# Masked query heads of a 16-head attention: one half moved to ScalarE, with new orders in phase 1

**Trace summary.** How to read it: one execution, slowest core, us unless ns; L and a number is a source line. 1 busy time by engine, 2 the same in 40 slices (tenths; PEclk the granted TensorE clock), 3 DMA queues, 4 the chain that set the end, 5 groups by cost and what they waited for, 6 DMA issues and landing times.

```text
span 1541.8 us, 19555 instructions
## 1 busy us (share of the span) xinstructions
PE 1316.4 (85%) x6744; PEld 960.6 (62%) x6744; DVE 1119.3 (73%) x2692; ACT 556.5 (36%) x1343; POOL 336.8 (22%) x288
## 2 busy tenths in 40 slices
PE   3589986898768987799779999998979797978998
PEld 2246653565445754376668888887464646567887
DVE  6897678776788677968477777777565647467776
ACT  1254453363444642364322322322424241412222
POOL 0121012011111001210345454460010101045451
PEclk9799998999999998899889999998999999979999
DMA  9500000000000000000371111110000000001100
GB/s 299 179 8 1 1 1 1 8 0 1 1 0 8 1 1 0 1 1 1 79 191 41 51 42 50 51 46 6 4 4 4 4 4 4 1 1 51 51 20 27
DMA packets 59381, 48.03 MB, mean 31 GB/s; under 512 B 6896, under 2 KB 56464, under 8 KB 58672
## 3 DMA queue, kind: packets, MB, share of 16 engines
q1 hardware_dynamic: 59312, 47.15, 10.4%
HBM read 46.09 MB, written 1.05 MB: 31 GB/s over the span
## 4 chain that ended last, share of the span: by engine, by line
PE 73%; DVE 18%; ACT 5%; issue 2%; POOL 1%; DMA 1%; SPq 0%; DVEq 0%; ACTq 0%; POOLq 0%
PE bank L659 54%; PE bank L835 7%; PE bank L997 4%; ACT pairs L1064 2%; PE bank L820 2%; PE bank L990 1%; DVE pairs L546 1%; PE bank L785 1%; PE bank L684 1%; DVE pairs L1341 1%; DVE pairs L1334 1%; DVE pairs L1335 1%; PE bank L976 1%; DVE pairs L1497 1%; DVE pairs L1512 1%
## 5 line engine op out<-in xcount | busy, mean ns | idle before, releaser
L659 PE MATMUL bank<-parts 128*128 128x512 f32 (+1 forms) x2400 | 428.3, 341 | 20.4 <-DVE arena L1686 11.9
L659 PEld LDWEIGHTS bank<-parts 128*128 128x128 f32 x2400 | 375.7, 193 | 72.8 <-DVE arena L1686 12.8
L594 POOL TENSOR_TENSOR pairs<-pairs,neg_half 128x1 f32<-128x1 f32 x104 | 60.2, 578 | 846.5 <-DVE pairs L1342 846.5
L659 PE MATMUL bank<-arena,pairs 128*128 128x512 f32 (+3 forms) x640 | 221.8, 493 | 24.4 <-ACT pairs L1064 16.5
L1064 ACT ACTIVATE pairs<-bank 128x512 f32<-128x512 f32 (+4 forms) x272 | 144.0, 553 | 259.0 <-PE bank L659 67.4
L659 PE MATMUL bank<-pairs 128*128 128x128 f32 (+1 forms) x704 | 171.6, 386 | 32.5 <-DVE pairs L546 20.4
L1718 DVE SCALAR_TENSOR_TENSOR x_sb<-bank,arena,x_sb 128x256 f32<-128x256 f32 x400 | 165.8, 476 | 20.8 <-PE bank L659 19.4
L659 PEld LDWEIGHTS bank<-arena,pairs 128*128 128x128 f32 (+1 forms) x640 | 110.8, 181 | 108.7 <-issue 67.8
L659 PEld LDWEIGHTS bank<-pairs 128*128 128x128 f32 x704 | 99.5, 202 | 69.5 <-issue 53.4
L562 POOL TENSOR_TENSOR parts<-arena,ones 128x768 fp32r<-128x768 f32 x50 | 93.2, 1865 | 200.5 <-PE bank L659 192.7
L1211 ACT ACTIVATE pairs<-bank 128x512 f32<-128x512 f32 x100 | 59.9, 599 | 195.8 <-PE bank L659 195.8
(11 more groups left out here) (175 smaller groups left out, 1649.0 us busy)
## 6 DMA issues: line engine op xcount, KB each, us to landing
arena<-L_ffn_weg SPq DMA_DIRECT2D x32, 128.0 KB, 2.2
arena<-L_ffn_weu SPq DMA_DIRECT2D x32, 128.0 KB, 2.3
arena<-L_ffn_wed SPq DMA_DIRECT2D x32, 128.0 KB, 2.4
arena<-L_ffn_W SPq DMA_DIRECT2D x2, 1024.0 KB, 5.8
arena<-ctx SPq DMA_DIRECT2D x16, 128.0 KB, 2.3
arena<-L_xattn_Wq SPq DMA_DIRECT2D x1, 2048.0 KB, 13.8
arena<-L_xattn_Wo SPq DMA_DIRECT2D x1, 2048.0 KB, 18.2
arena<-L_ffn_wq SPq DMA_DIRECT2D x1, 2048.0 KB, 11.0
```

The costliest lines, as they stand in the source:

```text
L594: ins = pool.tensor_tensor(w.st[:, 2:3], w.st[:, 1:2], neg_half[:, 0:1], ALU.pow)
L659: ins = pe.matmul(o, l, r, start=(k == 0), stop=(k == len(pairs) - 1))
```

**Old kernel.**

| | before |
|---|---|
| median of three runs | 1545.43 us (1545.02 to 1546.62) |
| profiled execution, time / span | 1543.62 us / 1541.8 us |
| TensorE (PE) busy in the span | 1316.4 us, 85% |
| VectorE (DVE) busy | 1119.3 us, 73% |
| ScalarE (ACT) busy | 556.5 us, 36% |
| GpSimd (POOL) busy | 336.8 us, 22% |
| mean granted TensorE clock | 0.947 of full speed |

**Reference program.**

```python
# layer 0, cross-attention; x: (128, 256) of one sequence, ctx: (128, 256)
h = layernorm(x)
q = (h @ Wq + bq).reshape(128, 16, 16)
k = (ctx @ Wk + bk).reshape(128, 16, 16)
v = (ctx @ Wv + bv).reshape(128, 16, 16)
s = einsum("qhd,khd->hqk", q, k) * 0.25          # 1 / sqrt(16)
p = softmax(s + mask)                            # by exponentials clipped at e**50
o = einsum("hqk,khd->qhd", p, v).reshape(128, 256) @ Wo + bo
x = x + layernorm(residual_scale * o) * gamma + beta
```

**Change tried.** The first half of the masked blocks is no longer written by VectorE. A vector of eight columns, `spread0`, holds the 0/1 mask times 0.25, another, `spread_b0`, the same times the bias; both are made once, ahead of phase 1. ScalarE then writes each of the eight blocks straight from PSUM with one activation, scale and bias taken per row from these columns. VectorE takes only the second half of q out of PSUM, and GpSimd spreads it as before. The second half of q now goes to bank 3 of the thread in place of bank 1, which holds the keys' projection before, so that TensorE waits for the keys ahead of the q projection. ScalarE has one more step in a turn of a thread, VectorE one fewer. The orders of phase 1 are new on all four engines, over their whole length.

```diff
     pe=(
-        "1110111110111011100000000000111110101111111000111101001110111011100101111110100101010000001111010011"
...
+        "1010101111000111100100010100110011100101101100110101100111011111100000111100000101010011011010101000"
...
     dve=(
-        "1111100111011001100110010111111001010111111000010100111101010110010010110101001010100100011010011100"
...
+        "1010010111110000101100110101011110100000101011111100000011110101001011010101011101101010010000011011"
...
     act=(
-        "1101111011000000111101101011111101110011111001111000010000111000100011100011111101111100000110110101"
...
+        "1010101111000100101010101011001111011011011000111101100011010000010001011111010011101110001100100001"
...
     pool=(
-        "1100111000111111000000110011111100011011011011000000001111110000101101110011000000111111000000111110"
-        "100000110010",
+        "1010101100101110110000110011100101100011111100000011001110001110001111110000001100111001011000111111"
+        "000000110001",
...
@@ -208,6 +209,7 @@
         bq0, bk0 = take(DC), take(DC)
         bv0, bo0, gam0, bet0 = take(D), take(D), take(D), take(D)
         rs0 = take(1)
+        spread0, spread_b0 = take(8), take(8)
         mask0 = take(B, dt=I32)
         lnw, lnb, b1r, b2r = take(D), take(D), take(1024), take(D)
         bq1, bk1, bv1 = take(2048), take(512), take(512)
@@ -292,7 +294,7 @@
         PROJECTED = (("l0x", "l0f", "l1x", "l1f"), ("l2x", "l2f", "l3x"))
         SUMMED = (("l0x", "l0f", "l1x"), ("l2x", "l2f", "l3x"))
 
-        THREAD_LINKS = (dict(l0x=13, l0f=26, l1x=8, l1a=21, l1f=20), dict(l2x=9, l2f=8, l3x=14))
+        THREAD_LINKS = (dict(l0x=12, l0f=26, l1x=8, l1a=21, l1f=20), dict(l2x=9, l2f=8, l3x=14))
 
         def in_turn(i, events, event, last=0):
 
@@ -316,7 +318,7 @@
 
             return nth(i, 8, 8 * TURNS + u)
 
-        LINKS = dict(prep=15, r1=34, r2=29)
+        LINKS = dict(prep=17, r1=34, r2=29)
 
 
         NORMS = dict(l0x=(2, 0), l0f=(2, 2), l1x=(6, 4), l1f=(3, 10), l2x=(1, 0), l2f=(1, 1), l3x=(3, 2))
@@ -698,14 +700,14 @@
                 turn(i, p, "l0x_hn", w.hn, 0)
                 yield
                 pe.wait_ge(st("rows_moved", p), moved_nth(i, "l0x_hn"))
+                pe.wait_ge(st("cross_keys", p), nth(i, 1))
                 for m in range(DC):
-                    ins = mm(b[1][:, m * P:(m + 1) * P],
+                    ins = mm(b[1 + 2 * m][:, m * P:(m + 1) * P],
                              [(wq0[:, c, m * P:(m + 1) * P], w.hT[:, c, :]) for c in range(DC)])
                 ins.then_inc(st("cross_q", p), 1)
                 for j in range(4):
                     yield
                     if j == 0:
-                        pe.wait_ge(st("cross_keys", p), nth(i, 1))
                         pe.wait_ge(st("cross_values", p), nth(i, 1))
                     m = j // 2
                     if j % 2 == 0:
@@ -1087,6 +1089,13 @@
                 ins.then_inc(st("cross_keys", p), 1)
                 yield
                 moved(i, p, "l0x_hn", b[0][:, 0:D], flat(w.hT))
+                yield
+                act.wait_ge(st("cross_q", p), nth(i, 1))
+                act.wait_ge(s("once_dve_own"), LINKS["prep"])
+                for h in range(8):
+                    ins = act.activation(w.big0[:, h * P:(h + 1) * P], b[1][:, 0:P], ACT.Identity,
+                                         bias=spread_b0[:, h:h + 1], scale=spread0[:, h:h + 1])
+                ins.then_inc(st("cross_wide0", p), 1)
                 for j in range(4):
                     yield
                     if j == 0:
@@ -1367,6 +1376,8 @@
                 quantise(K, [m], lambda k: raws[m], lambda k: raw_bf[m], lambda k: raw_q, lambda k: raw_s, 64,
                          [K.n], lambda k: "prep_w")
             landed(dve, "l0x")
+            K.after(K.done(dve.tensor_scalar(spread0, hmask0[:], 0.25, None, ALU.mult)))
+            K.after(K.done(dve.tensor_scalar(spread_b0, spread0, bq0[:, 0:1], None, ALU.mult)))
             k = K.done(dve.tensor_scalar(rs0, rs0, 0.0, 0.3, ALU.max, ALU.min))
             K.after(k)
             K.end()
@@ -1413,15 +1424,8 @@
                                   bv0.rearrange("p (h d) -> p h d", h=16), ALU.add).then_inc(st("cross_values", p), 1)
                 yield
                 dve.wait_ge(st("cross_q", p), nth(i, 1))
-                for m in (1, 0):
-                    ins = dve.tensor_scalar(w.big2[:, m * P:(m + 1) * P], b[1][:, m * P:(m + 1) * P],
-                                            bq0[:, m:m + 1], 0.25, ALU.add, ALU.mult)
-                    if m == 1:
-                        ins.then_inc(st("cross_qs", p), 1)
-                n = K.done(ins)
-                yield
-                K.after(n)
-                expand_queries(dve, w, 0).then_inc(st("cross_wide0", p), 1)
+                dve.tensor_scalar(w.big2[:, P:2 * P], b[3][:, P:2 * P], bq0[:, 1:2], 0.25, ALU.add, ALU.mult)\
+                    .then_inc(st("cross_qs", p), 1)
                 for j in range(4):
                     yield
                     dve.wait_ge(st("l0x_exp", p), nth(i, 4, j))
```

More of the change, by code:

```diff
@@ L40 @@
     pe=(
-        "1110111110111011100000000000111110101111111000111101001110111011100101111110100101010000001111010011"
[L42 to L46, removed]
+        "1010101111000111100100010100110011100101101100110101100111011111100000111100000101010011011010101000"
+        "0011110101111110000101100011001010010111110111010100000000000011110011111111100011111000001001101110"
+        "0001011010000101000101110100110100011011010111111000010110001100101000111011011101011000000000001100"
+        "1111111111100011011000010010111110001001000100010010011110100010011010001111100111001110111000110010"
+        "1000111111011101010000000000001111100111111110001110110000100110111001000110001010010001110101010101"
+        "000011110101110000011000100010001101",
         "1000000001000100110100100110010100000010010110111011101111110110101101101111000000101000010100101000"
@@ L52 @@
     dve=(
-        "1111100111011001100110010111111001010111111000010100111101010110010010110101001010100100011010011100"
[L54 to L58, removed]
+        "1010010111110000101100110101011110100000101011111100000011110101001011010101011101101010010000011011"
+        "1010101001100110111001000001101111101101100101100110010011011110010101111011000000110101101010111100"
+        "1011010100100100001010000000011011010011100110101011101000000110111110101010100101110100010111010110"
+        "0101001010010111011011101011110100101101010000100000101010000000111001011100100011101100110100010111"
+        "1110011110010011011001001101111001010111111001000001110110101011010010110101001001000010100000000101"
+        "110100111000110110110100001000001101",
         "0001010000000001111111111100000101111001010001001001011001000001111111111100000101111001010001001001"
@@ L62 @@
     act=(
-        "1101111011000000111101101011111101110011111001111000010000111000100011100011111101111100000110110101"
-        "0000000010101000010011111111111101111011011101001000110001100001100011100010011011101100110110010100"
-        "0000000010101000000111111111101101011111101110000100000000111000100011100011111101110001100011110100"
-        "1000000010101000000100110101111100111001000011101110011000010000001000011010010111000111000111111000",
+        "1010101111000100101010101011001111011011011000111101100011010000010001011111010011101110001100100001"
+        "0101011111100000000011110001111111110111001110010000110000110100000100001111110100111101100011100000"
+        "0101001111101010000000111010011111111101110001010100010110010100010000001011101001101011100111110100"
+        "0001100011111110000000001111011001111111011100111001000011000110010000010000111111010011100001110000"
+        "00110010",
         "1000110000000000010111011111011010101111000111000000000000111011111101101010111100011100000000000110"
```

**Predicted.** The prediction took a chain of short TensorE-VectorE steps to bound phase 1, with no engine full. Saving 8 us of TensorE's wait and 8 of VectorE's work, less 6 of cost, gave 10 us less: 1535 us, between 1518 and 1551.

**Outcome.** The kernel needs nearly the same time, 0.25% less.

The changed kernel takes 1541.92 us (median of 11 runs, 1539.32 to 1543.67) against 1545.64 us before (11 runs, 1543.70 to 1547.12): a ratio of 0.9975, with a 95% interval of 0.9967 to 0.9983. That is 3.7 us less, where 10 us had been forecast.

The account below looks back on a forecast made before the run.

Parts of the forecast that it names:

- What bounds phase 1: Phase 1: no engine full; a chain of short steps between TensorE and VectorE sets the pace, TensorE idling; no size given.
- The saving: Phase 1, eight turns: 8 us from TensorE's wait for the first scores plus 8 us of VectorE's work, 16 us saved.
- The first scores would start about 1 us earlier a turn: After the q projection: first scores start 2.6 us or so after it in place of 3.6, 8 us in all.
- A third of VectorE's relief on the path: VectorE without the product and one PSUM read: of 24 us of work removed, a third, 8 us, counts as time saved.
- hold each other up: Masked product: VectorE's half (2.76 us, 1.21 at best) and GpSimd's (1.90 us), side by side, were said to slow each other.
- A second loss: ScalarE's 2.5 us block delays the other thread's exponentials and PSUM copies, for which TensorE waits; part of the 6 us.
- The cost: Phase 1: 6 us set against the saving, for ScalarE's block delaying the other thread and for new orders everywhere.
- The direction: Whole kernel: faster, with chance 0.63, against 0.13 for the same and 0.24 for slower.
- The rival: Phase 1: new orders or ScalarE's block cost 26 us against 16 saved, about 1555 us; chance of slower 0.24.

**Why the prediction was right in direction and wrong in size.**

The main cause of the small gain: TensorE's first score matmuls wait for ScalarE's eight activations and ScalarE's other work stands behind them, and the new orders, which shorten that wait, cost time of their own. With one of the eight activations left and the old orders (those of the kernel before) kept, the kernel ran 18.5 us faster than before; the change as made gained 3.9 by the ratio (3.7 by the medians). The 14.7 us between the two are uncertain by some 2.5 us. Counted one way the new orders take 9.1 of them and the other seven activations 5.6; counted the other way the seven activations take 17 under the old orders and the new orders give 2.5 back. All four are differences of measured kernels, each uncertain by some 2 to 4 us: what the orders are worth depends on what the activations cost, and only the sum is one number. (The uncertainties are estimates from the intervals of the ratios.)

- **What bounds phase 1.** The prediction said that no engine is full and that a chain of short steps between TensorE and VectorE sets the pace, with TensorE idle where the other thread has nothing ready. The waits bear this out: in the changed kernel TensorE's longest are for VectorE, 63.6 us at the quantised rows of the feed-forward. It does not hold in every stretch, as from 300 to 380 us TensorE was busy 78.3 of 80 us.
- **The saving, forecast as 16 us** (8 from TensorE's wait, 8 from VectorE's relief). With the old orders and one activation in place of eight the kernel gained 18.5 us. This is nearer to an upper bound than to a test of the two terms, as the scores there start earlier than eight activations allow.
- **The first scores would start about 1 us earlier a turn.** TensorE's total wait for the blocks fell from 20.4 to 10.6 us in the changed kernel, near the 8 us forecast. Under the old orders it fell only to 16.1 us, and at one sequence TensorE still stood idle 3.09 us in place of 3.59. The eight activations took 2.90 us, not the 2.5 that had been worked out from two of the same shape, so they shorten the chain by half a microsecond; the rest of the fall comes with the new orders.
- **A third of VectorE's relief on the path.** No run isolates this share. The reason given, that GpSimd's product holds up what VectorE does instead, was seen: in the kernel with the old orders and ScalarE's activations a VectorE operation of two SBUF inputs took 2.58 us beside GpSimd's product, in place of 1.22. In the changed kernel it happened at two of the eight sequences, where an operation of 0.48 us took 2.20 and 2.11: that is 3.4 us of VectorE's 24, too little to be the reason for counting only a third. By the Trainium skill, SBUF — State Buffer, section Who interferes with whom, a VectorE instruction with two SBUF inputs contends with a GpSimd instruction that reads SBUF. The trace agrees, with 2.76 us for VectorE's old product beside GpSimd's and 1.21 at the one sequence where it ran alone. That the two products "hold each other up" does not hold: GpSimd's started 0.2 us ahead and took 1.90 us all the same, so only VectorE's was held up. A second loss had been named for TensorE alone: under the old orders VectorE too waited, 4.11 us at one sequence, for exponentials that now stood behind ScalarE's blocks.
- **The cost, set at 6 us for ScalarE's block and the new orders together. This is the step that failed.** From the kernel with the old orders and one activation to the changed one it measured 14.7 us: 9.1 for the orders (with one activation in both: 0.9939 against 0.9880) and 5.6 for seven activations under them (0.9975 against 0.9939). Under the old orders the activations cost 17 us alone, about half because the scores wait for them (9.3 us) and half because ScalarE's other work stands behind them (7.9 us). The prediction had booked such a wait in its saving, by counting only 1 of the 3.6 us a turn as saved. Booked that way, the old orders show a saving of 9.2 us in place of 16, and a cost of 7.9 us for the block's delay of other work. For the new orders no run parts the 5.6 us into wait and work, so how much of the miss belongs to the saving there stays open. ScalarE's low load, 30 and 36 of 80 us, had been read as room. What counted was that at this place it had the other thread's exponentials to do, and that nothing else was ready on TensorE.
- **The direction.** It came out right partly by luck. The move to ScalarE alone gained 1.4 us, not clear of zero, and the new orders alone made the kernel 4.3 us slower; that each makes the other worth more was not in the prediction.
- **The rival, that orders or block cost more than the saving.** It named the right cost; 14.7 us is short of the 26 us that it gave for a slower kernel.

Why the new orders cost 9.1 us is read from the traces, not isolated. All three kernels with them show 63.6 to 64.2 us of TensorE waiting for the quantised rows, all five with the old orders 23.2 to 28.7, whoever writes the blocks. From the second turn on, the two threads' first attentions are 13.5 to 18.3 us apart in the three kernels with the new orders and 33.8 to 41.2 in the five with the old. In one stretch of 15 us of the changed kernel VectorE was busy 13.3 us and TensorE 3.1. The mean granted clock of TensorE is lower too, 0.927 to 0.932 against 0.941 to 0.952. Other waits fell under the new orders, so the 38 us more at this place are not the net cost. An order that hides the blocks and keeps the two feed-forwards apart was not tried.

**What to carry to other kernels.**

An engine that is busy 36% of the time can still be the wrong one to give work to: look at what it does in the 3 us in which the next engine waits for the result, and count the moved work's own length as wait unless the waiting engine has something else to do; here seven activations of 19.5 us in all cost 17 under the old orders and 5.6 under the new. Test a change of engine and a change of order apart before the sum is believed; here one gained 1.4 us alone, the other lost 4.3 us alone, and together they gained 3.9. Look at how far apart two threads that share engines run: the new orders, which halved that distance, cost 9.1 us with one activation in both kernels. The Trainium skill, Perfetto Trace Analysis, section Optimization Strategy, says of kernels whose most-contended engine changes over time that "performance may be improved by interleaving those regimes". The stretch with VectorE at 13.3 and TensorE at 3.1 of 15 us fits this, as a case in which that interleaving was lost, though no run isolates what the stretch cost.

**What the runs showed of the hardware that was not expected.**

A short idle time on TensorE can have a tail. Busy time and granted clock of ten microseconds from about the end of the q projection on, of the kernel with the old orders and ScalarE's eight activations (two sequences), and of the one with the old orders and one activation; between them, TensorE's first scores at the two sequences:

```profile
560.00:570.00 10.00, 6.91 (x34) 3.20 (x33) 3.48 (x10) 9.01 (x29) 1.90 (x1) 0.83 0.00 0
597.50:607.50 10.00, 6.23 (x18) 2.50 (x21) 5.69 (x11) 6.21 (x13) 1.90 (x1) 0.66 0.01 2
```

```profile
563.60 5.37 PE L661 MATMUL bank<-pairs 128*128 128x512 f32 x8 [3.09 <-ACT pairs L1096]
...
601.58 1.19 PE L661 MATMUL bank<-pairs 128*128 128x512 f32 x1 [3.77 <-ACT pairs L1096]
```

```profile
549.00:559.00 10.00, 9.22 (x70) 5.46 (x70) 5.36 (x12) 8.64 (x32) 1.90 (x1) 1.00 0.01 2
```

Behind 3.09 us and 3.77 us of idle time the clock was granted at 0.83 and 0.66 in these stretches, that is for a part of them at the lower of its two levels, 1.2 GHz in place of 2.4. At the first of the two sequences eight records of the score matmuls then took 5.37 us; behind 0.64 us of idle time, at a clock of 1.00, they took 3.76. With the 3.09 us filled by matmuls whose results nobody uses, at a clock of 1.00 from 559 to 569 us, they took 3.60, but the fillers were some 2 us too long and that kernel was not clearly faster. Not every such wait had this tail: in the changed kernel eight records behind 3.09 us of idle time took 5.37 us at one sequence and 3.68 us at another.

```profile
232.18 3.68 PE L661 MATMUL bank<-pairs 128*128 128x512 f32 x8 [3.09 <-ACT pairs L1096]
```

Of a VectorE and a GpSimd operation at the same time, one can be held up by about the length of the other. In the changed kernel, beside GpSimd's product of 1.90 us that began at 587.31:

```profile
587.38 2.11 DVE L1362 SCALAR_TENSOR_TENSOR pairs<-pairs,arena 128x256 f32<-128x256 f32 x1 [0.40 <-POOL pairs L596]
```

This VectorE operation has a median of 0.48 us. In the kernel with the new orders and VectorE's product put back, VectorE's product began at 593.30 at one sequence, 0.05 us ahead of GpSimd's, and took 1.23 us; there GpSimd's took 2.94.
